# Probabilities times values in two halves of the TensorE array

**Profile.** The page is one execution under the profiler, slowest core; times in us unless marked ns, Lnnn a source line. Parts: engine busy times, 40 slices in busy tenths (PEclk is TensorE's granted clock), DMA queues, the critical chain, the costliest instruction groups (busy, mean ns, idle before and its releaser), DMA issues.

```text
span 219.2 us, 5668 instructions
## 1 busy us (share of the span) xinstructions
PE 206.0 (94%) x2267; PEld 188.2 (86%) x2267; DVE 151.1 (69%) x397; ACT 105.6 (48%) x236; POOL 33.9 (15%) x42
## 2 busy tenths in 40 slices
PE   7999799998889899999999999999999998889994
PEld 3776799896779799999999999999999888679894
DVE  1004379888699686968696869686967778576634
ACT  2002034442446912891289128922893595366470
POOL 9000159430021010301030103010301000101000
PEclk9999999999999999999999999999999999999999
DMA  6997762442432422431310131012200130010011
GB/s 172 352 367 254 247 202 84 146 71 51 46 130 51 90 114 48 57 118 39 56 19 0 39 55 20 1 40 54 21 3 36 39 30 9 0 40 0 0 40 54
DMA packets 35546, 17.52 MB, mean 80 GB/s; under 512 B 27840, under 2 KB 32832, under 8 KB 35520
## 3 DMA queue, kind: packets, MB, share of 16 engines
q1 hardware_dynamic: 34464, 14.77, 25.9%
q10 hardware_dynamic: 1056, 2.38, 3.2%
HBM read 13.88 MB, written 3.27 MB: 78 GB/s over the span
## 4 chain that ended last, share of the span: by engine, by line
PE 68%; DVE 12%; ACT 7%; SPq 4%; DMA 4%; issue 3%; POOL 1%; ACTq 0%; DVEq 0%
PE d L271 43%; PE v L271 7%; PE a_ps L271 5%; PE s_ps L271 5%; DMA wqkv_raw<-wqkv 4%; PE a_ps L368 2%; ACT pinv_s L685 2%; PE a_ps L345 2%; SPq L211 2%; SPq L210 2%; DVE st L808 1%; DVE wt_s L850 1%; ACT gl_hi L689 1%; PE v L302 1%; DVE xT L826 1%
## 5 line engine op out<-in xcount | busy, mean ns | idle before, releaser
L1064 POOL TENSOR_TENSOR rstd<-ve,mhalf 128x2 f32<-128x2 f32 (+1 forms) x18 | 12.6, 701 | 167.0 <-DVE ve L812 166.9
L271 PE MATMUL d<-xT,win_s 128*128 128x256 f32 x230 | 29.5, 283 | 1.2 <-DVE wt_s L927 0.8
L271 PEld LDWEIGHTS d<-xT,win_s 128*128 128x128 f32 x230 | 27.6, 188 | 2.5 <-issue 1.0
L919 DVE TENSOR_TENSOR gl_lo<-pinv_s,gl_hi 128x512 fp32r<-128x512 f32 (+1 forms) x26 | 17.6, 681 | 17.7 <-ACT gl_hi L689 17.7
L271 PE MATMUL d<-wf,x_s 128*128 128x192 f32 x156 | 28.1, 331 | 1.6 <-DVE wf L884 1.6
L271 PEld LDWEIGHTS d<-wf,x_s 128*128 128x128 f32 x156 | 25.0, 190 | 2.9 <-DVE wf L884 2.1
L632 ACT ACTIVATE pexp<-ssub 128x408 f32<-128x408 f32 x16 | 8.7, 544 | 34.8 <-DVE ssub L834 34.7
L271 PE MATMUL d<-w_s,gl_hi 128*128 128x384 f32 x90 | 21.2, 351 | 0.8 <-ACT gl_hi L689 0.8
L271 PE MATMUL d<-xT,wqkv_s 128*96 128x256 f32 (+1 forms) x150 | 21.5, 289 | 0.0
L860 DVE TENSOR_SCALAR kbd<-kT,mask_s 96x544 f32<-96x544 f32 x48 | 21.1, 508 | 0.0
L685 ACT ACTIVATE pinv_s<-d,bin_s 128x256 f32<-128x256 f32 x46 | 19.0, 465 | 2.5 <-PE d L271 2.2
(11 more groups left out here) (124 smaller groups left out, 378.9 us busy)
## 6 DMA issues: line engine op xcount, KB each, us to landing
x_s<-xt SPq DMA_DIRECT2D x6, 768.0 KB, 6.5
wt_s<-wt SPq DMA_DIRECT2D x8, 288.0 KB, 4.9
x_s<-xt ACTq DMA_DIRECT2D x2, 768.0 KB, 5.0
v_dram<-wt_s SPq DMA_DIRECT2D x8, 192.0 KB, 2.0
vbd<-v_dram SPq DMA_DIRECT2D x96, 16.0 KB, 2.0
out_p<-wt_s SPq DMA_DIRECT2D x8, 192.0 KB, 2.0
pinv_s<-pinvt SPq DMA_DIRECT2D x8, 128.0 KB, 5.4
wqkv_raw<-w ACTq DMA_DIRECT2D x1, 576.0 KB, 3.9
```

The lines of the kernel that those rows point to most:

```text
L271: return pe.matmul(out, lhsT, rhs, start=start, stop=stop)
L919: dve.tensor_tensor(gl[1][:, at, cols], gl_raw[:, n % 2, 0:k * w].rearrange("p (c n) -> p c n", c=k), gl[0][:, at, cols].bitcast(F32), ALU ...
L1064: pool.tensor_tensor(rstd[:, ln, at:at + n], ve[:, ln, at:at + n], mhalf[:, 0:n], ALU.pow).then_inc(pool_rstd, 1)
```

**Timings so far.**

| | before |
|---|---|
| median of 3 runs | 220.64 us (219.92 to 220.69) |
| profiled execution | 220.99 us |
| its span | 219.2 us, mean granted TensorE clock 0.999 |
| TensorE matmul busy | 206.0 us (94%) |
| TensorE weight load busy | 188.2 us (86%) |
| VectorE busy | 151.1 us (69%) |
| ScalarE busy | 105.6 us (48%) |
| GpSimd busy | 33.9 us (15%) |
| chain that ended last, PE's share | 68% |

**Reference program.**

```python
h = tok(x)                                   # (128, 16, 192): patches times (pinv folded into proj_weight) + bias
h = concat([cls_tok, h], axis=1)             # (128, 17, 192)
# attention: 12 heads of 16 features
qkv = layernorm(h) @ w_qkv + b_qkv
scores = einsum('bhsd,bhtd->bhst', q, k) / sqrt(16)
attn = softmax(scores, axis=-1)
ctx = einsum('bhst,bhtd->bhsd', attn, v)     # the product that the change touches
h = h + (ctx @ w_out + b_out)
# feed-forward: 192 -> 768 -> 192, exact gelu
h = h + gelu(layernorm(h) @ in_weight.T + in_bias) @ out_weight
```

**Change tried.** The six heads of a half are cut once more into two parts of three. Their 51 keys lie at array rows 0 to 50 and 64 to 114, so each part is a matmul of 51 rows and 48 columns (`EQ`) in one half of 64 array rows, and a step has 64 matmuls in place of 32. The two parts write to two different PSUM banks, adjacent ones addressed as a pair. The exponentials are laid out with a gap (128 columns a half instead of 102; the gap is set to zero once), their transposes and the copy `pT` have 128 rows, `vbd` has half the columns, and the scaling by the inverse sums is two operations, one for each bank. Some waits move because the banks are now shared otherwise.

```diff
+HQ = HH // 2
+KQ = HQ * NT
+EQ = HQ * DK
...
-        vbd = sb("vbd", [HK, 2, GB, 2, EH])
+        vbd = sb("vbd", [P, 2, GB, 2, EQ])
...
-        pexp = sb("pexp", [P, 2, HEADS * NT])
+        pexp = sb("pexp", [P, 2, 2, P])
...
-        pT = sb("pT", [HK, 2, 2, 2, P])
+        pT = sb("pT", [P, 2, 2, 2, P])
...
-        d_ps = [pb("d0"), pb("d1"), pb("d2"), pb("d3")]
-        s_ps, a_ps = pb("s_ps"), pb("a_ps")
-        v_ps = [pb("v0"), pb("v1")]
+        d_pair = ctx.enter_context(nc.psum_tensor("d01", [P, 2, 512], F32))
+        va_pair = ctx.enter_context(nc.psum_tensor("va", [P, 2, 512], F32))
+        d_ps = [d_pair[:, 0], d_pair[:, 1], pb("d2"), pb("d3")]
+        s_ps, a_ps = pb("s_ps"), va_pair[:, 1]
+        v_ps = [va_pair[:, 0], pb("v1")]
...
         def attn_bank(s):
 
-            return v_ps[0] if s == 1 else a_ps
+            return d_ps[0] if s == 1 else a_ps
+
+        def pv_pair(s):
+
+            return d_pair if s == 1 else va_pair
+
+        def key_row(h):
+
+            return (h // HQ) * (P // 2) + (h % HQ) * NT
+
+        def groups(t):
+
+            return t[:].rearrange("p a f (r k) -> p (a f r) k", r=2)[:, :, 0:KQ]
...
                 if s == 1:
-                    pe.wait_ge(dve_h, TILES * 3 + 1)
+                    pe.wait_ge(dve_val, 2)
...
-                        last = pe.transpose(attn_bank(s)[0:HK, (tl * 2 + hf) * P:(tl * 2 + hf + 1) * P],
-                                            pexp[:, tl, hf * HK:(hf + 1) * HK], id_s[:, :])
+                        last = pe.transpose(attn_bank(s)[:, (tl * 2 + hf) * P:(tl * 2 + hf + 1) * P],
+                                            pexp[:, tl, hf, :], id_s[:, :])
...
                 if s == 0:
                     pe.wait_ge(vcls_in, 16 * HH)
+                    pe.wait_ge(dve_h, TILES * 3 + 1)
+                elif s == 1:
+                    pe.wait_ge(dve_h, TILES * 3 + 2)
+                elif s % STEPS == 0 and v_early(g + 1):
+                    pe.wait_ge(dve_val, g + 2)
                 for tl in range(2):
                     for hf in range(2):
                         for j in range(4):
-                            last = mm(attn_bank(s)[32 * j:32 * j + 32, tl * E + hf * EH:tl * E + (hf + 1) * EH],
-                                      pT[:, s % 2, tl, hf, 32 * j:32 * j + 32],
-                                      vbd[:, g % 2, (s % STEPS) * SB + tl * 4 + j, hf, :], True, True)
+                            for r in range(2):
+                                at, rows = (tl * 2 + hf) * EQ, slice(r * P // 2, r * P // 2 + KQ)
+                                last = mm(pv_pair(s)[32 * j:32 * j + 32, r, at:at + EQ],
+                                          pT[rows, s % 2, tl, hf, 32 * j:32 * j + 32],
+                                          vbd[rows, g % 2, (s % STEPS) * SB + tl * 4 + j, hf, :], True, True)
...
-                link(dve.tensor_reduce(ssum[:], pexp[:].rearrange("p a (h k) -> p (a h) k", k=NT), AX.X, ALU.add))
+                link(dve.tensor_reduce(ssum[:].rearrange("p (g h) -> p g h", h=HQ),
+                                       groups(pexp).rearrange("p g (h k) -> p g h k", k=NT), AX.X, ALU.add))
...
-                dve.tensor_tensor(cx.rearrange("p a (h d) -> p (a h) d", d=DK),
-                                  attn_bank(s)[:, 0:2 * E].rearrange("p (h d) -> p h d", d=DK),
-                                  rinv[:].unsqueeze(2).to_broadcast([P, 2 * HEADS, DK]),
-                                  ALU.mult).then_inc(dve_cx, 1)
+                for r in range(2):
+                    ins = dve.tensor_tensor(
+                        cx.rearrange("p a (f r h d) -> p r (a f) h d", f=2, r=2, d=DK)[:, r],
+                        pv_pair(s)[:, r, 0:4 * EQ].rearrange("p (g h d) -> p g h d", h=HQ, d=DK),
+                        rinv[:].rearrange("p (g r h) -> p r g h", r=2, h=HQ)[:, r].unsqueeze(3).to_broadcast(
+                            [P, 4, HQ, DK]), ALU.mult)
+                ins.then_inc(dve_cx, 1)
```

More of the change, by code:

```diff
@@ L234, in place_v @@
                         at = hf * EH + h * DK
-                        sp.dma_start(vbd[h * NT:h * NT + NP, g % 2, :, hf, h * DK:(h + 1) * DK],
+                        sp.dma_start(vbd[key_row(h):key_row(h) + NP, g % 2, :, hf,
+                                         h % HQ * DK:(h % HQ + 1) * DK],
                                      v_dram[g].rearrange("(b t) e -> t b e", t=NP)[:, :, at:at + DK]
@@ L248, in _ @@
             for h in range(HH):
-                sp.dma_start(vbd[h * NT + NP:h * NT + NT, :, :, :, h * DK:(h + 1) * DK].rearrange(
+                row = key_row(h) + NP
+                sp.dma_start(vbd[row:row + 1, :, :, :, h % HQ * DK:(h % HQ + 1) * DK].rearrange(
                     "p r b f d -> p (r b f) d"), vcls_dram.rearrange(
@@ L338, in p_transposes @@
                 pe.wait_ge(act_exp, s + 1)
+                if s == 0:
+                    pe.wait_ge(dve_init, 3)
                 if s == 1:
-                    pe.wait_ge(dve_h, TILES * 3 + 1)
+                    pe.wait_ge(dve_val, 2)
                 if s >= 2:
@@ L419, in project_group @@
                 if f == 2 and v_early(p):
-                    pe.wait_ge(act_ct, 2)
                     pe.wait_ge(dve_val, p)
@@ L631, in exp @@
                     act.wait_ge(pe_pt, s)
-                act.activation(pexp[:], ssub[:], ACT.Exp, scale=SCALE).then_inc(act_exp, 1)
+                if s == 0:
+                    act.wait_ge(dve_init, 3)
+                act.activation(groups(pexp), ssub[:].rearrange("p a (g k) -> p (a g) k", k=KQ), ACT.Exp,
+                               scale=SCALE).then_inc(act_exp, 1)
             def p_out(s):
                 act.wait_ge(pe_pt, s + 1)
-                act.activation(pT[:, s % 2].rearrange("p a b q -> p (a b q)"), attn_bank(s)[0:HK, :], ACT.Copy).then_inc(act_pt, 1)
+                act.activation(pT[:, s % 2].rearrange("p a b q -> p (a b q)"), attn_bank(s)[:, :],
+                               ACT.Copy).then_inc(act_pt, 1)
             def c_out(s):
@@ L877, in _ @@
             ins.then_inc(dve_init, 1)
+            dve.memset(pexp[:].rearrange("p a f k -> p (a f k)"), 0.0).then_inc(dve_init, 1)
             dve.wait_ge(act_w, 1)
```

**After the run.** Change in run time: +1.4%.

| | before | after |
|---|---|---|
| median | 220.66 us (219.92 to 221.04, 8 runs) | 224.18 us (222.03 to 225.66, 8 runs) |
| ratio | | 1.0138, 95% interval 1.0101 to 1.0174 |
| profiled execution, its span | 220.99 us, 219.2 us | 224.78 us, 223.0 us |
| mean granted TensorE clock | 0.999 | 0.992 |
| TensorE matmuls | 2267 | 2779 |

The kernel became 1.4% slower, where 217.2 us had been forecast. The executions after the change lie further apart than before. The one with the clock granted in full throughout took 222.03 us; the others had a mean clock of 0.985 to 0.998.

A forecast was written before the change was run, and what follows sets the result against it. TensorE was taken to bound the kernel where the change acts; about 4 us off the sixteen products, less 0.5 us charged for added work, gave 217.2 us, range 214.5 to 221.5.

The forecast's parts named there:

- What bounds the kernel: Steady loop: TensorE runs with hardly a gap, longest wait 1.6 us outside it, so savings reach the end almost whole.
- The size of the saving: Sixteen products of probabilities and values: each from 0.80 us to 0.64 or 0.32-0.40; 2.5 to 6.5 us off, 4 taken.
- The feared way to the other side: Split products: serial pair price or no row-half overlap; 1.6 us each, 13 us more, 233 us; slower had chance 0.20.
- The small terms: Two scalings (up to 0.15 us more on VectorE), wait for value projection's copy, 128-row transposes: 0.5 us charged for all.

**Why the prediction was wrong.**

The main cause of the 1.4% is that TensorE ran out of instructions early in the loop. The change adds 1024 of them (512 weight loads and 512 matmuls), and some of the densest groups follow each other from 53 to 63 us. TensorE was held up inside two groups of scores (0.42 and 1.39 us more than before from the scores to the next group), and after the longer pause its granted clock fell from 2.4 to 1.2 GHz for a while, which cost another 1.53 us: together 3.34 of the 3.38 us that this stretch lost in the profiled execution. The run that shows it: with half of the split product left out in the first three of sixteen steps, at most 0.8 us of work, and nothing else undone, the kernel took 220.63 us, against 224.18 with the whole change and 220.60 for the kernel before, run beside it. The saving that should have stood against this loss did not come: a product and the scores behind it took 1.56 us before and 1.61 after.

- *What bounds the kernel: right in the later loop, not in the early steps.* The forecast said that TensorE goes from group to group with hardly a gap, so that a change in its work shows in the end. From 105 to 174 us it does. In the early steps it already waited 0.65 to 0.75 us for VectorE or ScalarE three times between 53 and 63 us. With half of the split product left out in the first three steps, three products were 1.0 us shorter than before and this part of the kernel only 0.42 us, since two of those waits grew by 0.26 and 0.27.
- *The size of the saving: wrong.* The forecast took 5 ns for each pair of weight load and matmul plus 40 ns of columns for eight array tiles side by side, hence 0.64 us or less for a product of 0.80 us, and 2.5 to 6.5 us in all. The product measured 0.73 us by the chain. With half the columns left out it took 0.67 us, with half the pairs left out 0.47 us. So eight tiles do work side by side, but the second 32 pairs cost 8 ns each and not 5, and columns hardly count any more. The Trainium skill ("TensorE: Matmul & The Clock Gate", Part 3) puts about 4 ns of issue on each tile packed into the array; measured here, with a weight load for every matmul, it is twice that.
- *What the neighbour group pays: missed.* Before, the product of the first step of a group was followed by scores that use the array in the same shape (all rows, strips of 32 columns), and the scores took 0.76 us by the chain. After the split the shapes differ and they take 0.88 us, as they did elsewhere already. From the first matmul of the product to the first of the next group it was 0.68 us before (126.44 to 127.12) and 0.74 after (130.04 to 130.78) in the first step of a group; in the second step, where the next group is of another shape both times, 0.79 before (133.80 to 134.59) and 0.73 after (137.46 to 138.19). One loses 0.06 us, the other gains 0.06. That is why the second half of the kernel, with nine products, is as long as before: 114.13 and 114.23 us. The Trainium skill ("TensorEngine Tiling (Array Packing)", Key Properties) says that a change of tiling mode drains TensorE; the 0.12 us on the scores agree with it, though no run changed the shape alone.
- *The feared way to the other side: did not come.* It was that the two row halves do not overlap, 1.6 us for a product and 233 us in all. The product is 0.73 us. The kernel got slower another way, which the forecast did not have: it priced the additional instructions only where they execute, and put the transfers that bring them at nothing. What they cost was the 3.34 us above, if the clock's fall behind the longer pause is counted with them, and some 1.4 us in the one execution whose clock stayed full (222.03 us).
- *The instruction supply.* TensorE's instruction transfers of 16 KB went from 18 to 22. One of them started only when a 768 KB image load was all but done, and TensorE went on 2.2 us after its start. With the image loads a group later it started 1.3 us sooner, the pause after the same matmul fell from 1.58 to 0.35 us, the clock stayed up, and the time was 222.52 us. In that run, too, and with half the columns, TensorE went on 2.2 to 2.4 us after such a transfer had started. The same later loads in the kernel before changed nothing (220.29 us). The Trainium skill ("Runtime: NRT & Kernel Launch", Instruction fetch mechanics) describes refills in blocks of 16 KB, 256 instructions, through a DMA queue of the sequencer, and calls their cost mostly hidden. The block size agrees with the traces, and with the 250 instructions, besides waits on semaphores, that lie between the two places where TensorE was held up; that the cost is hidden held before the change and not after it.
- *The small terms: about right.* Two scalings in place of one took 0.62 us instead of 0.56 on VectorE, and in the loop the product does not wait for the copy of the projected values: it still follows the embedding without a gap.

Still open is the rest with later image loads: 222.52 us is 0.85% above the kernel before. The stretch from the scores of the first step to those of the eighth explains 1.0 us of it in the profiled execution (63.23 against 62.22 us). Most of this is the earlier of the two pauses, which was not shorter but longer: 1.60 us from the scores to the next group, against 1.28 with the whole change and 0.86 before. The later one adds 0.17 (1.76 against 1.59 us). The earlier one has no image load beside it, so the supply falls behind there by itself. Most of the remainder lies in the first 43 us, where the profiled executions of all kernels scatter by up to 1.1 us (first scores at 42.16 to 43.24 us), and is not explained. That a shortage of instructions is what stops TensorE is inferred from the count of pairs, the fixed place of the pause, its answer to the image load and its end 2.2 to 2.4 us after the start of a transfer; the profile itself names no cause for it. That the clock fell because of the pause is not shown either. After a pause of 1.28 us, with half the columns, it hardly fell (mean 0.999), and it also fell in executions of kernels whose profiles show no such pause: the mean was 0.992 in 5 of 31 of the kernel before (221.99 to 222.84 us) and 0.991 or 0.992 in 4 of 10 with half of the split product left out in the first three steps. With the whole change it was 0.992 or lower in 5 of 8. The change made it more frequent; what decides it stays open.

**What to carry to other kernels.**

A small matmul that is split over more tiles of the array saves columns and adds a price for each piece. Here a set of eight pieces side by side, with 40 ns of columns, took 91 ns (eight such sets in 0.73 us), and half the columns took only 8 ns off it: each further pair of weight load and matmul cost 8 ns by itself. Count, too, the instructions that a split adds and look where they are densest: an engine that runs through its program faster also needs its instructions sooner, and their transfers share the DMA engines with large loads. Look at what shape the groups before and after use: here the scores behind the product lost 0.12 us, more than the 0.07 that the product saved.

**What was not expected of the hardware.**

- TensorE stopped in the middle of a group with all its operands in place, and the profile shows it only as a wait for "issue". The mark of it is that the pause stood after the same 24th matmul of the same group in three kernels, with lengths of 1.58, 1.28 and 0.35 us, and that it ended 2.2 to 2.4 us after the start of an instruction transfer each time.
- The longer pause, in a stretch that already had waits of 0.7 and 0.8 us, was followed by a clock of 1.2 GHz, which cost 1.53 us, as much as the pause. Whether it comes differs from execution to execution, and it comes in the kernel before as well: the mean clock of the changed kernel ran from 0.985 to 1.0, its time from 222.03 to 225.66 us, whereas with the later image loads nine executions stayed within 0.9 us.
